# Layer 3's convolution computed beside the next image's first attention, two rows of the image at a time

## The chip, the cores and the metric

The kernel runs on one core of one Trainium2 chip. The metric is the device time of one execution over all eight images, in microseconds (us); lower is better.

## The reference

Eight images of 56 x 56 pixels and 256 channels pass four layers, each of the form x = x + layer(group_norm(x)):

```python
x = x + L0(gn(x))   # attention in 7 x 7 regions of 64 pixels: each region picks 4 regions,
                    # each query keeps the 32 best of 256 scores; plus a depthwise 3 x 3 ("lepe")
x = x + L1(gn(x))   # five diffusion steps with depthwise 3 x 3 gates
x = x + L2(gn(x))   # attention in 8 x 8 windows of 49 pixels, windows weighted by a learned gauss
x = x + L3(gn(x))   # full 3 x 3 convolution, 256 -> 256 channels, weights reduced to their sign:

def L3(x, w):
    wb = jnp.sign(jnp.clip(w.astype(float16).astype(float32), -1.0, 1.0))
    return conv_general_dilated(x, wb, (1, 1), 'SAME')
```

gn takes mean and variance over the whole image in 32 groups of channels. Layer 3 of one image and layer 0 of the next have nothing to do with each other.

## The kernel before

The program is written out by hand for each engine, with semaphores (`Stage`) between them; each engine runs its instructions in the order of the text. One image is done after the other (`Fori(0, B)`), through: load and transpose to channels on partitions (`res`, L1835, L1860, L1902), group norm (`dve_gn`, `act_gn`, into the padded image `xnp`), layer 0 (`*_project`, `*_attend0`, `*_output`), layer 1, layer 2, layer 3 with the store.

**The first attention** (`attend0`) goes through 49 regions. VectorE finds the 32 best scores of each query with MAX8 and MATCH_REPLACE8 (L1440, L1444), 32 instructions a region, on scores in `sc_sb`, which has two buffers: the scores of region r+2 can be copied in (ScalarE, L1023) when region r's exponentials are done. When VectorE has finished a region (`topped`), ScalarE makes the exponentials (L1029 to L1031), POOL subtracts (L1655), TensorE transposes (`turn`, L632), ScalarE copies (L1035), TensorE multiplies by the values (`values`, L639). TensorE's order in region r is: the last `values` of r-1, `turn_out` of r-2 (L650, L651, which hands the finished region back), the scores of r+2 (L622), then four times `turn` and `values`. ScalarE's order is: last copy of r-1, scores' copy, copy of `turn_out` (L1039), then four times exponentials and copies. The depthwise convolution of layer 0 (`lepe`, L658) is put into this: two or three of its nine taps stand in each region, after the second `turn`, as the tables `SECOND_HALF` and `FIRST_HALF` say, in bank 7.

```python
for j in range(TILES):
    turn(r, j)
    if j > 0:
        ...
        values(r, s, v, j - 1)
    if j == 1 and ahead:
        lepe(*ahead)
```

**Layer 3** (`pe_layer3`, `act_layer3`, `dve_layer3`, `act_store`, `sp_store`) splits the normed image into three bf16 parts whose sum is the FP32 value (ScalarE L1013, L1016; VectorE L1403, L1407), over the whole image, then does seven chunks of eight rows: 3 parts x 9 taps x 2 halves of the input channels x 2 of the output channels = 108 matmuls (L903) with the weights `w3s` as the stationary operand and 448 pixels moving; VectorE adds `res` (L1414), TensorE transposes back (L918), ScalarE copies (L1197), SP stores (L535). Nothing else runs meanwhile but the load of the next image, which SP issues (L1790) before the stores.

## Time and profile before

| | |
|---|---|
| time, median of 3 runs | 14879.65 us (14867.69 to 14896.05) |
| the profiled execution's own time | 14882.4 us |
| its span, from the first to the last instruction | 14880.4 us |
| busy: TensorE, its weight loads | 12206.5 us (82%), 7470.9 us (50%) |
| busy: VectorE, ScalarE, POOL | 9907.0 (67%), 5236.6 (35%), 4454.7 us (30%) |
| granted TensorE clock, mean | 0.824 |
| HBM | read 496.89 MB, written 179.85 MB, 45 GB/s |

PE is TensorE, PEld its weight loads, DVE VectorE, ACT ScalarE, SPq the DMA queue of SyncE. A row of the trace tells in brackets how long the engine stood idle before it and whose end released it. The granted clock is 1.0 at 2.4 GHz and 0.5 at 1.2 GHz. Busy shares are means over stages with different limits, so the stages of one image (the third, from 3618 to 5468 us) are looked at one by one.

### The profile page before, as it was taken

The page shows a single profiled execution, that of the slowest core. Times are in us where ns is not written, and L with a number is a line of the kernel's source. Part 1 is how long each engine was busy: PE and PEld are TensorE (multiplying, and loading weights), DVE is VectorE, ACT ScalarE, POOL GpSimd, SP SyncE. Part 2 cuts the span into 40 slices and gives each one's busy share as a digit, 9 for nine tenths or more (in the row PEclk, how much of TensorE's full clock was granted, in tenths as well). Part 3 has the DMA queues.
Part 4 walks back from the last instruction along what each step waited for, and adds up shares of the span by engine and source line. Part 5 has one row for each costly group of instructions (what it writes and reads, how often), then busy time and mean ns, then how long its engine had stood idle before and what let it go on. Part 6 is the DMA issues. An engine that isn't in the chain of part 4 may idle for free. (4 is left out here: it accounts for less than half of the span.)

```text
span 14880.4 us, 271328 instructions
## 1 busy us (share of the span) xinstructions
PE 12206.5 (82%) x76960; PEld 7470.9 (50%) x76960; DVE 9907.0 (67%) x27760; ACT 5236.6 (35%) x14307; POOL 4454.7 (30%) x5717
## 2 busy tenths in 40 slices
PE   6788887889878887788977889778897798977989
PEld 3455644556445564455644556445564455644556
DVE  5976359763597636976369763697626975279752
ACT  3632236322363223632146321462214622146221
POOL 1233312333123331243312433124331243312433
PEclk8789787897878978789787997879978799777997
DMA  2100411004110041100421003210132101321013
GB/s 72 51 6 19 98 58 50 4 21 96 58 50 3 26 92 60 50 1 27 92 60 49 1 30 89 62 47 1 34 86 62 46 1 37 83 64 44 1 39 83
DMA packets 1099249, 688.39 MB, mean 46 GB/s; under 512 B 583778, under 2 KB 1041650, under 8 KB 1098354
## 3 DMA queue, kind: packets, MB, share of 16 engines
q1 hardware_dynamic: 1032818, 574.39, 14.4%
q0 software_dynamic: 65536, 103.01, 2.6%
q8 instruction: 446, 7.31, 0.2%
q14 instruction: 449, 3.68, 0.1%
HBM read 496.89 MB, written 179.85 MB: 45 GB/s over the span
## 5 line engine op out<-in xcount | busy, mean ns | idle before, releaser
L1444 DVE MATCH_REPLACE8 scratch<-scratch 128x256 f32<-128x256 f32 x6272 | 2495.7, 410 | 0.0
L1440 DVE MAX8 scratch<-scratch 128x8 f32<-128x256 f32 x6272 | 2184.7, 411 | 172.1 <-ACT scratch L1023 171.7
L1655 POOL TENSOR_TENSOR scratch<-scratch 128x256 f32<-128x256 f32 x1568 | 1141.4, 728 | 3775.4 <-ACT scratch L1031 3775.4
L632 PE MATMUL bank<-mat,scratch 128*128 128x128 f32 x3136 | 865.8, 369 | 1207.0 <-POOL scratch L1655 1062.5
L658 PE MATMUL bank<-vpad,diag 128*128 (+1 forms) x2016 | 1424.9, 864 | 7.4 <-ACT scratch L958 7.4
L632 PEld LDWEIGHTS bank<-mat,scratch 128*128 128x128 f32 x3136 | 434.3, 177 | 1834.7 <-issue 1381.3
L1599 DVE TENSOR_TENSOR scratch<-scratch,bank 128x2240 f32<-128x2240 f32 x448 | 1112.7, 2484 | 288.2 <-ACT scratch L1142 153.6
L521 POOL DMA_DIRECT2D scratch<-v_dram x2048 | 1067.5, 521 | 742.3 <-issue 339.0
L1035 ACT ACTIVATE scratch<-bank 128x256 f32<-128x256 f32 x1568 | 599.5, 382 | 1158.5 <-PE bank L632 1111.1
L858 PEld LDWEIGHTS bank<-scratch 98*128 98x128 f32 x4096 | 884.5, 328 | 166.1 <-issue 166.1
L858 PE MATMUL bank<-scratch 98*128 98x49 f32 x4096 | 924.7, 412 | 29.2 <-issue 18.5
L1277 DVE TENSOR_SCALAR scratch<-bank,bias 128x392 f32<-128x392 f32 (+1 forms) x360 | 232.1, 652 | 996.5 <-PE bank L593 989.6
L639 PE MATMUL bank<-scratch 128*64 128x32 f32 x12544 | 817.0, 259 | 90.8 <-ACT scratch L1035 63.8
L903 PE MATMUL bank<-vpad,w3s 128*128 (+1 forms) x4032 | 796.3, 358 | 88.8 <-ACT vpad L1013 88.8
L773 PE MATMUL bank<-scratch,mat 128*128 128x448 f32 x1120 | 573.9, 596 | 344.7 <-DVE scratch L1599 275.8
L639 PEld LDWEIGHTS bank<-scratch 128*64 128x64 f32 x12544 | 634.5, 171 | 428.8 <-issue 299.4
L1142 ACT ACTIVATE scratch<-bank 128x448 f32<-128x448 f32 x336 | 182.9, 544 | 1849.2 <-PE bank L785 1849.2
L658 PEld LDWEIGHTS bank<-vpad,diag 128*128 128x128 f32 x2016 | 555.5, 298 | 495.4 <-issue 473.2
L1030 ACT ACTIVATE scratch<-scratch 128x256 f32<-128x256 f32 x1568 | 784.8, 500 | 0.0
L1031 ACT ACTIVATE scratch<-scratch 128x256 f32<-128x256 f32 x1568 | 782.5, 499 | 0.0
L1414 DVE TENSOR_TENSOR scratch<-res,bank 128x448 f32<-128x448 f32 x112 | 64.6, 618 | 1055.2 <-PE bank L903 1055.2
L1592 DVE TENSOR_TENSOR scratch<-scratch,xnp 128x1120 f32<-128x1120 f32 x224 | 423.3, 1928 | 351.9 <-ACT scratch L1146 351.9
(232 smaller groups left out, 23475.5 us busy)
## 6 DMA issues: line engine op xcount, KB each, us to landing
scratch<-k_dram SPq DMA_DIRECT2D x1568, 64.0 KB, 1.9
scratch<-v_dram SPq DMA_DIRECT2D x1568, 64.0 KB, 2.1
scratch<-v_dram POOLq DMA_DIRECT2D x2048, 49.0 KB, 2.3
scratch<-k_dram SPq DMA_DIRECT2D x1024, 49.0 KB, 2.1
diag_g<-k_dram SPq DMA_DIRECT2D x1024, 49.0 KB, 2.1
scratch<-in_x SPq DMA_DIRECT2D x63, 448.0 KB, 7.5
q_dram<-scratch SPq DMA_DIRECT2D x56, 448.0 KB, 2.5
k_dram<-scratch SPq DMA_DIRECT2D x56, 448.0 KB, 3.1
```

The source lines that it names most:

```text
L521: pool.dma_start(v2g[TOK2 * (t % 2):TOK2 * (t % 2) + TOK2, s, i, t // 2], v2_dram[bass.ds(ids[i * TOPK + t], 1)].rearrange("r t c -> (r t) ...
L632: t = pe.transpose(bank[:, 4, c * P:(c + 1) * P], ee[:, j, c * P:(c + 1) * P], ident)
L639: m = pe.matmul(bank[64 * a:64 * a + 64, 5 + s, j * HD:(j + 1) * HD], lhsT=pt[:, j % 2, c, a * 64:a * 64 + 64], rhs=vg[:, v, c, a * P + 32 ...
L658: m = pe.matmul(bank[:, 7, 0:BLK[0]], lhsT=diag[:, t, a, :], rhs=region_view(VP0[:, a, t // 3:t // 3 + H, t % 3:t % 3 + W], 0, row), start ...
L858: m = pe.matmul(bank[:, 4 + s, (2 * a + i) * TOK2:(2 * a + i + 1) * TOK2], lhsT=v2g[0:HK2, v, i, c, a * P:(a + 1) * P], rhs=pt2[0:HK2, s, ...
L903: m = pe.matmul(bank[:, b + o, 0:CHUNK], lhsT=w3s[:, t, q, o::2], rhs=parts[k][:, q, bass.ds(8 * g + t // 3, 8), t % 3:t % 3 + W], start=n ...
L1030: act.activation(er[:, j, :], rem[:, s, j, :], ACT.Exp, bias=nmax[:, s, j:j + 1])
L1031: act.activation(ee[:, j, :], sc_sb[:, s, j, :], ACT.Exp, bias=nmax[:, s, j:j + 1]).then_inc(exped.sem, 1)
L1440: dve.max(best[:, s, j, 8 * k:8 * k + 8], src[:, j]).then_inc(step, 1)
L1444: dve.match_replace(rem[:, s, j], best[:, s, j, 8 * k:8 * k + 8], src[:, j], REMOVED).then_inc(step, 1)
L1599: m = dve.tensor_tensor(prod[p], coef[p], bank[:, p, 0:A1].unsqueeze(1).to_broadcast([P, TERMS, A1]), ALU.mult)
L1655: pool.tensor_tensor(ee[:, j, :], ee[:, j, :], er[:, j, :], ALU.subtract).then_inc(kept.sem, 1)
```

## The change

Layer 3 of an image is no longer a stage. After the last group norm its scale and bias are kept in `gc`, and x stays in `res`; the next image is transposed into `att` (`x_new`), from where SP writes it to `res_dram` (`sp_spill`), and it is fetched into `res` at the end of the attention (`sp_fetch`). During the next image's first attention:

- ScalarE and POOL make the three bf16 parts of the image before, eight rows at a time (`act_first`, `pool_rest`, `act_second`, `pool_third`), seven spans in all: two ahead of region 0, then one each lap of eight regions. Parts 1 and 2 lie interleaved in `xnp`'s place, at 64 pixels a row, part 3 in `diag_g1` and behind `vpad`.
- TensorE makes 28 tiles of two image rows (`pe_tile`), now with the pixels (120 of them, with the 8 between the rows) as the stationary operand and the 256 output channels moving: 54 bf16 matmuls, and four FP32 ones with the identity that add `res`. A third of a tile stands behind each of `values` 0, 1 and 2 of the regions 3 to 7 of a lap (28 tiles: the last lap has three); the regions 1 and 2 of a lap carry a `lepe` block of nine taps each, three by three; region 8 carries nothing. All share bank 7, one job after the other (`side_mm`, `side_evac`).
- ScalarE copies a tile to `tok` at the start of the next region, behind the copy of `turn_out`, and issues its two stores itself.
- The first image's pass computes on zeros; its rows are written again at the end, when the last image's layer 3 is done by itself (`pe_last`, `act_last`).

Gathered values of layer 2 move to `xnp`'s place. The diff, cut to its core:

```diff
+LAP_TILES = 5
+SPANS = H // 8
+JOBS = 2 * R0 + H // 2
+SLOTS = (17, 11)
+PITCH = 64
+PX = (H + 2) * PITCH
+TILE = PITCH + W
...
+xp = xflat.bitcast(BF16).rearrange("p (q n k) -> p q n k", q=2, k=2)
+third = [v.bitcast(BF16) for v in (dg1[:, 0:PX // 2], vpad[:, 2 * PN:2 * PN + PX // 2])]
...
+    sp.wait_ge(*res_out.at(img, 32))
+    sp.wait_ge(*side_mm.at(img, JOBS))
     sp.sem_inc(passed, 1)
+    for q in range(2):
+        sp.dma_start(res[:, q], res_dram[:, q]).then_inc(res_in.sem, 16)
...
-            if j == 1 and ahead:
-                lepe(*ahead)
+            if j > 0 and aside:
+                aside(j - 1)
     def lap(i, first=False, last=False):
+        def aside(n):
+            job = 2 + (2 + LAP_TILES) * i + n - 1
+            if n <= 2:
+                return lambda k: lepe(job, i + 1, n - 1, k)
+            if n <= 2 + LAP_TILES and not (last and n > 5):
+                t = n - 3
+                return lambda k: pe_tile(pe, img, LAP_TILES * i + t, 7, k, job, SPANS if last else i + (2 if t < 3 else 3))
+            return None
         for n in range(1, 2 * VS + 1):
-            if n in SECOND_HALF:
-                ahead = (i + 1, 1, SECOND_HALF[n])
-            else:
-                ahead = None if last else (i + 2, 0, FIRST_HALF[n])
+            done = 2 if first and n <= 3 else 7 * i - 3 if n <= 3 else 7 * i + 4
             region(2 * VS * i + n, n % VS, VS * i + n // 2 + 2, 2 * i + n // VS + 1, second=first and n == 1,
-                   last=last and n >= 2 * VS - 1, ahead=ahead)
+                   last=last and n >= 2 * VS - 1, done=done, aside=aside(n))
...
+def pe_tile(pe, img, tile, b, k, job, spans):
+    o = bank[0:TILE, b, 0:C]
+    if k == 0:
+        pe.wait_ge(*side_evac.at(img, job))
+        pe.wait_ge(*third_made.at(img, spans))
+        pe.sem_inc(passed, 1)
+    for t in range(TAPS):
+        for q in range(2):
+            at = bass.ds((2 * tile + t // 3) * PITCH + t % 3, TILE)
+            x = xp[:, q, at, k] if k < 2 else third[q][:, at]
+            m = pe.matmul(o, lhsT=x, rhs=w3s[:, t, q, :], start=(k, t, q) == (0, 0, 0), stop=(k, t, q) == (2, TAPS - 1, 1))
+    if k == 0:
+        for y in range(2):
+            for q in range(2):
+                pe.matmul(bank[PITCH * y:PITCH * y + W, b, q:C:2], lhsT=res[:, q, bass.ds((2 * tile + y) * W, W)], rhs=ident, start=False, stop=False)
+    if k == 2:
+        m.then_inc(side_mm.sem, 1)
...
+def act_first(act, img, g):
+    act.wait_ge(*res_done.at(img, 0))
+    act.wait_ge(*third_made.at(img, g))
+    act.wait_ge(*edges_made.at(img, 1))
+    act.sem_inc(passed, 1)
+    act.activation(xrest, res[:, :, bass.ds(g * CHUNK, CHUNK)].rearrange("p q (y x) -> p q y x", x=W), ACT.Identity, bias=gc[:, 1:2], scale=gc[:, 0:1])
+    act.drain()
+    act.activation(xp_rows(g, 0), xrest, ACT.Copy).then_inc(first_made.sem, 1)
+def act_second(act, img, g):
+    act.wait_ge(*rest_made.at(img, g + 1))
+    act.activation(xp_rows(g, 1), xrest, ACT.Copy).then_inc(second_made.sem, 1)
+def act_tile(act, img, of, i, t, b, job):
+    s = t % 2
+    act.wait_ge(*side_mm.at(img, job + 1))
+    act.wait_ge(*y_out[s].at(img, 32 * ((3 - s) * i + t // 2)))
+    act.activation(tok[s][0:TILE], bank[0:TILE, b, 0:C], ACT.Copy).then_inc(side_evac.sem, 1)
+    act.wait_ge(*side_evac.at(img, job + 1))
+    act.sem_inc(passed, 1)
+    for y in range(2):
+        act.dma_start(out[of, bass.ds(2 * (LAP_TILES * i + t) + y, 1)].rearrange("y x c -> (y x) c"), tok[s][PITCH * y:PITCH * y + W]).then_inc(y_out[s].sem, 16)
...
+        if aside:
+            aside()
...
+    act_first(act, img, 0)
+    act_second(act, img, 0)
+    act_first(act, img, 1)
     region(0, 0, first=True)
-    evac_lepe(1, 0)
+    act_second(act, img, 1)
     def lap(i, first=False, last=False):
+        def aside(n):
+            job = 2 + (2 + LAP_TILES) * i + n - 1
+            if 1 <= n <= 2:
+                return lambda: evac_lepe(job, i + 1, n - 1)
+            if 3 <= n <= 2 + LAP_TILES and not (last and n > 5):
+                return lambda: act_tile(act, img, (img + B - 1) % B, i, n - 3, 7, job)
+            return None
         for n in range(1, 2 * VS + 1):
-            region(2 * VS * i + n, n % 2, second=first and n == 1, last=last and n >= 2 * VS - 1, before_last=last and n == 2 * VS)
-            if n == max(SECOND_HALF):
-                evac_lepe(i + 1, 1)
-            if n == max(FIRST_HALF) and not last:
-                evac_lepe(i + 2, 0)
+            region(2 * VS * i + n, n % 2, second=first and n == 1, last=last and n >= 2 * VS - 1, before_last=last and n == 2 * VS, aside=aside(n - 1))
+            if n == 1 and not last:
+                act_first(act, img, i + 2)
+            if n == 3 and not last:
+                act_second(act, img, i + 2)
...
+        dve.tensor_copy(gc[:, :], gm[:, 3:5])
+        dve.drain().then_inc(res_done.sem, 1)
+        return
...
+    pool_rest(pool, img, 0)
+    pool_third(pool, img, 0)
+    pool_rest(pool, img, 1)
+    region(0)
+    pool_third(pool, img, 1)
+    with pool.Fori(0, LAPS - 1) as i:
+        for n in range(1, 2 * VS + 1):
+            region(2 * VS * i + n)
+            if n == 1:
+                pool_rest(pool, img, i + 2)
+            if n == 3:
+                pool_third(pool, img, i + 2)
...
+def pool_rest(pool, img, g):
+    pool.wait_ge(*first_made.at(img, g + 1))
+    pool.tensor_tensor(xrest, xrest, xp_rows(g, 0), ALU.subtract).then_inc(rest_made.sem, 1)
+def pool_third(pool, img, g):
+    pool.wait_ge(*second_made.at(img, g + 1))
+    for q in range(2):
+        m = pool.tensor_tensor(part_rows(third[q], g), xrest[:, q], xp_rows(g, 1)[:, q], ALU.subtract)
+    m.then_inc(third_made.sem, 1)
...
+        sp_spill(sp, img)
         sp_project(sp, img, 0)
         sp_gather0(sp, img)
+        sp_fetch(sp, img)
         sp.sem_inc(passed, 1)
         sp_project(sp, img, 1)
         sp_gather2(sp, img)
         sp.wait_ge(*out2_evac.at(img, NP2))
         sp.sem_inc(passed, 1)
+        for s in range(2):
+            sp.wait_ge(*y_out[s].at(img, 32 * SLOTS[s]))
+            sp.sem_inc(passed, 1)
         load((img + 1) % B)
-        sp_store(sp, img)
...
         pe_gn(pe, img, 3)
-        pe_layer3(pe, img)
+    pe_last(pe)
...
         act_gn(act, img, 3)
-        act.wait_ge(*xn_v.at(img, 4))
-        act.wait_ge(*xn_a.at(img, 4))
-        act_layer3(act, img)
-        act_store(act, img)
+    act_last(act)
...
-    dve.memset(xnp[:, :, :, :], 0.0)
+    dve.memset(xflat[:, :], 0.0)
+    dve.memset(res[:, :, :], 0.0)
+    dve.memset(gc[:, :], 0.0)
```

On TensorE, region 3 of the first lap before (L632 is `turn`, L639 `values`, L658 a tap of `lepe`, L650 and L651 `turn_out`):

```order
L632 MATMUL bank<-mat,scratch 128x128 x4
L639 MATMUL bank<-scratch 64x32 x4
L658 MATMUL bank<-vpad,diag 128x448 x3
L632 MATMUL bank<-mat,scratch 128x128 x2
L639 MATMUL bank<-scratch 64x32 x4
L632 MATMUL bank<-mat,scratch 128x128 x2
L639 MATMUL bank<-scratch 64x32 x8
L650 MATMUL bank<-att,mat 128x128
L651 MATMUL bank<-mat,scratch 128x128
```

and the same region in the change (L656 is `turn`, L663 `values`, L936 and L940 `pe_tile`):

```order
L656 MATMUL bank<-mat,scratch 128x128 x4
L663 MATMUL bank<-scratch 64x32 x4
L929 REGISTER_ALU
L936 MATMUL bank<-w3s,xnp 120x256 x18
L940 MATMUL bank<-mat,res 56x128 x4
L656 MATMUL bank<-mat,scratch 128x128 x2
L663 MATMUL bank<-scratch 64x32 x4
L936 MATMUL bank<-w3s,xnp 120x256 x18
L656 MATMUL bank<-mat,scratch 128x128 x2
L663 MATMUL bank<-scratch 64x32 x4
L936 MATMUL bank<-w3s,diag_g 120x256
L936 MATMUL bank<-w3s,vpad 120x256
```

The last two rows come nine times in turn; then follow `values` and `turn_out`. Three taps have become 54 bf16 matmuls and four FP32 ones, in three places, the last of them ahead of `turn_out`.

On ScalarE, the end of that region and the start of the next, in the change (L1094 the copy of a `turn`, L1082 of scores, L1098 of `turn_out`, L1054 and L1058 `act_tile`, L1088 to L1090 the exponentials):

```order
L1094 ACTIVATE scratch<-bank 128x256
L1081 REGISTER_ALU
L1082 ACTIVATE scratch<-bank 128x256
L1097 REGISTER_ALU
L1098 ACTIVATE att<-bank 128x2x64
L1053 ISA
L1054 ACTIVATE scratch<-bank 120x256
L1058 ISA
L1058 DMA out_x<-scratch 56x256
L1058 ISA
L1058 DMA out_x<-scratch 56x256
L1088 ACTIVATE scratch<-scratch 128x32
```

Before, the exponentials follow the copy of `turn_out` at once.

## Rows read from the trace of the kernel before

**Rows 1.** Two stages: window, length, busy PE, PEld, DVE, ACT, POOL, clock, DMA

```profile
3618.70:3787.70 169.00, 152.56 (x812) 80.02 (x812) 25.01 (x21) 23.17 (x20) 7.01 (x1) 0.95 0.07 20
...
3908.00:4519.00 611.00, 442.43 (x3192) 248.07 (x3190) 583.26 (x2507) 363.47 (x1240) 142.65 (x196) 0.73 0.18 49
```

**Rows 2.** Groups of the first attention, 3908 to 4519: busy, mean ns, idle before

```profile
L1444 DVE MATCH_REPLACE8 scratch<-scratch 128x256 f32<-128x256 f32 x784 | 311.7, 409 | 0.0
L1440 DVE MAX8 scratch<-scratch 128x8 f32<-128x256 f32 x784 | 272.8, 410 | 21.3 <-ACT scratch L1023 21.2
...
L1655 POOL TENSOR_TENSOR scratch<-scratch 128x256 f32<-128x256 f32 x196 | 142.7, 728 | 471.7 <-ACT scratch L1031 471.7
```

**Rows 3.** Timeline around one hand-back: start, length, engine, line, idle before

```profile
4161.27 0.44 PE L632 MATMUL bank<-mat,scratch 128*128 128x128 f32 x2
...
4162.65 0.48 PE L650 MATMUL bank<-att,mat 128*128 x2
...
4163.49 0.28 ACT L1039 ACTIVATE att<-bank 128x128 f32 x1 [1.09 <-PE bank L651]
...
4165.80 0.43 PE L632 MATMUL bank<-mat,scratch 128*128 128x128 f32 x2 [1.79 <-POOL scratch L1655]
...
4166.27 0.38 ACT L1035 ACTIVATE scratch<-bank 128x256 f32<-128x256 f32 x1 [0.30 <-PE bank L632]
...
4167.89 3.90 PE L658 MATMUL bank<-vpad,diag 128*128 x6
...
4171.63 0.38 PE L632 MATMUL bank<-mat,scratch 128*128 128x128 f32 x2
...
4172.48 0.44 PE L632 MATMUL bank<-mat,scratch 128*128 128x128 f32 x2
```

**Rows 4.** Two windows at half clock, columns as in rows 1

```profile
4153.80:4160.50 6.70, 6.23 (x19) 2.96 (x18) 6.70 (x29) 3.39 (x12) 1.92 (x3) 0.51 0.18 49
...
4167.40:4170.70 3.30, 3.30 (x12) 1.94 (x13) 3.30 (x15) 2.26 (x8) 1.45 (x2) 0.51 0.31 86
```

**Rows 5.** Timeline of TensorE where no lepe stands, at half clock

```profile
4480.80 0.80 PE L650 MATMUL bank<-att,mat 128*128 128x128 f32 x2
...
4492.65 0.80 PE L650 MATMUL bank<-att,mat 128*128 128x128 f32 x2
```

**Rows 6.** Timelines of TensorE: layer 3 full and half clock, its loads, FP32 projections

```profile
3650.59 13.96 PE L903 MATMUL bank<-vpad,w3s 128*128 x72
...
3630.80 0.15 PEld L903 LDWEIGHTS bank<-vpad,w3s 128*128 128x128 bf16 x1 [0.23 <-issue]
...
L903 PEld LDWEIGHTS bank<-att,w3s x108: 96/97/98, 3643.5 to 3692.5; 128*128 128x128 bf16 x108
...
3850.23 0.19 PEld L593 LDWEIGHTS bank<-xnp,w0t 128*128 128x128 f32 x1 [0.24 <-issue]
```

**Rows 7.** Timeline of layer 0's projection: FP32, 64 columns loaded

```profile
3851.94 1.04 PE L606 MATMUL bank<-mat,scratch 128*64 128x128 f32 x8
```

**Rows 8.** Timeline of the second attention, at half clock

```profile
5300.55 3.49 PEld L858 LDWEIGHTS bank<-scratch 98*128 98x128 f32 x16 [0.56 <-issue]
```

**Rows 9.** Timelines of all engines where layer 3 begins and ends, and its start in the last image

```profile
3618.70 0.20 ACT L932 ACTIVATE gm<-gm 128x1 f32<-128x1 f32 x1 [3.44 <-DVEq L1232]
...
3589.71 4.25 SPq L1790 DMA_DIRECT2D scratch<-in_x  x7
...
3787.74 8.32 PE L1835 MATMUL bank<-mat,scratch 112*128 112x112 f32 x56 [5.90 <-DMA out_x<-scratch]
...
14711.44 0.20 ACT L932 ACTIVATE gm<-gm 128x1 f32<-128x1 f32 x1 [3.44 <-DVEq L1232]
```

**Rows 10.** Single lines: durations min/median/max in ns, time to landing; mean of a group

```profile
L1790 SPq DMA_DIRECT2D scratch<-in_x x63: 337/350/1673, 86.6 to 14685.2; - x63
...
DMA to landing us min/median/max: 3.5/7.5/12.1
...
L1885 DVE MEMSET xnp<- 128x6728 f32 x1 | 5.7, 5665 | 1.5 <-issue 1.5
```

More of the change, by code:

```diff
@@ L409, in build_blocks @@
         w3_made = stage("w3_made", 0)
[L410 to L413 removed]
+        first_made = stage("first_made", SPANS)
+        rest_made = stage("rest_made", SPANS)
+        second_made = stage("second_made", SPANS)
+        third_made = stage("third_made", SPANS, 1)
+        res_out = stage("res_out", 32)
+        res_in = stage("res_in", 32)
         diag_made = [stage(f"diag_made{k}", 1) for k in range(4)]
@@ L651, in turn_out, with lepe, region @@
                 pe.matmul(bank[:, 4, 2 * P:3 * P], lhsT=osb[:, :, :].rearrange("p j d -> p (j d)"), rhs=ident, start=False, stop=True).then_inc(o_turned.sem, 1)
-            def lepe(row, a, taps, wait=True):
-                if taps[0] == 0:
-                    pe.wait_ge(*lepe_evac.at(img, 2 * row + a))
-                for t in taps:
+            def lepe(job, row, a, third):
+                if third == 0 and not (isinstance(job, int) and job == 0):
+                    pe.wait_ge(*side_evac.at(img, job))
+                    pe.sem_inc(passed, 1)
+                for t in range(3 * third, 3 * third + 3):
                     m = pe.matmul(bank[:, 7, 0:BLK[0]], lhsT=diag[:, t, a, :], rhs=region_view(VP0[:, a, t // 3:t // 3 + H, t % 3:t % 3 + W], 0, row),
                                   start=t == 0, stop=t == TAPS - 1)
-                if taps[-1] == TAPS - 1:
-                    m.then_inc(lepe_mm.sem, 1)
-            def region(r, v, nth_next, nth, first=False, second=False, last=False, ahead=None):
+                if third == 2:
+                    m.then_inc(side_mm.sem, 1)
+            def region(r, v, nth_next, nth, first=False, second=False, last=False, done=2, aside=None):
                 s = v % 2
@@ L697, in pe_attend0 @@
             pe.sem_inc(passed, 1)
-            lepe(0, 0, range(TAPS))
+            for k in range(3):
+                lepe(0, 0, 0, k)
             pe.wait_ge(*kq_in[0].at(img, 80))
@@ L701, in pe_attend0 @@
                 score(0, 0, j)
-            lepe(0, 1, range(TAPS))
+            for k in range(3):
+                lepe(1, 0, 1, k)
             pe.wait_ge(*kq_in[1].at(img, 80))
@@ L705, in pe_attend0 @@
                 score(1, 1, j)
-            region(0, 0, 2, 1, first=True, ahead=(1, 0, range(TAPS)))
+            region(0, 0, 2, 1, first=True)
             lap(0, first=True)
-            with pe.Fori(1, LAPS - 1) as i:
+            for i in range(1, LAPS - 1):
                 lap(i)
@@ L930, in act_gn, with pe_last @@
+        def pe_last(pe):
+            for t in range(H // 2):
+                for k in range(3):
+                    pe_tile(pe, B, t, 6 + t % 2, k, max(t - 1, 0), min((2 * t + 2) // 8 + 1, SPANS))
         def act_gn(act, img, n):
@@ L1039, in out_evac, with evac_lepe, region @@
                 act.activation(att[:, :, bass.ds(r * TOK0, TOK0)], bank[:, 4, 2 * P:3 * P].rearrange("p (a t) -> p a t", a=2), ACT.Copy).then_inc(o_evac.sem, 1)
-            def evac_lepe(row, a):
-                act.wait_ge(*lepe_mm.at(img, 2 * row + a + 1))
-                act.activation(att[:, a, bass.ds(row * BLK[0], BLK[0])], bank[:, 7, 0:BLK[0]], ACT.Identity, bias=lepe_b[:, a:a + 1]).then_inc(lepe_evac.sem, 1)
-            def region(r, s, first=False, second=False, last=False, before_last=False):
+            def evac_lepe(job, row, a):
+                act.wait_ge(*side_mm.at(img, job + 1))
+                act.activation(att[:, a, bass.ds(row * BLK[0], BLK[0])], bank[:, 7, 0:BLK[0]], ACT.Identity, bias=lepe_b[:, a:a + 1]).then_inc(side_evac.sem, 1)
+            def region(r, s, first=False, second=False, last=False, before_last=False, aside=None):
                 if not first:
@@ L1651, in pool_attend0, with region @@
         def pool_attend0(pool, img):
-            with pool.Fori(0, REG0) as r:
+            def region(r):
                 for j in range(TILES):
@@ L1930, in _ @@
                 pool.memset(vpad[:, :], 0.0)
+                pool.memset(dg1[:, 0:PX // 2], 0.0)
                 pool.drain()
@@ L1940, in _ @@
                 pool_gather2(pool, img)
+            pool.wait_ge(*res_done.at(B, 0))
+            pool.memset(vpad[:, 2 * PN:2 * PN + PX // 2], 0.0)
+            pool.memset(dg1[:, 0:PX // 2], 0.0)
+            pool_edges(pool, xflat.rearrange("p (q y x) -> p q y x", q=2, x=PITCH))
+            for g in range(SPANS):
+                pool_rest(pool, B, g)
+                pool_third(pool, B, g)
 _BN1 = [f"L1_conv_{n}_{k}" for n in ("g", "g1", "out") for k in ("gamma", "beta", "mean", "var")]
```

214 lines of the change are left out of this document (94 added, 120 removed).

## The prediction

> **What bounds the kernel now.** I read the busy times by stage first. Of the third image, 611 us are the first attention and 169 are layer 3 with its store [rows 1]. In layer 3 TensorE is busy 152.6 of 169 us and its granted clock is 0.95: the stage is bound by TensorE. In the attention VectorE is busy 583 of 611 us, TensorE's clock is 0.73, and the costly lines are VectorE's MAX8 and MATCH_REPLACE8, whose only waits are the first ones of the stage [rows 1, 2]. Two starts of TensorE's hand-back of a region stand 11.85 us apart [rows 5] and 583/49 regions is 11.9: a region costs 12.0 us and VectorE sets it. So the change moves work from a stage that it fills alone to one where TensorE has gaps. What has to be asked is how long the gaps are, and whether anything waits behind the work put into them.
>
> **The loop that lies under VectorE's.** A region has a ring through three engines. TensorE gives region r-2 back (L650, L651), ScalarE copies it out (L1039) and only then starts the exponentials (L1029 to L1031), POOL subtracts (L1655), and TensorE transposes (L632) [rows 3]. What TensorE does beside `turn` and `values` stands in this ring before L650, so it adds to it one to one. Today it isn't the bound. Its length at full clock: L650 to the first L632 4162.65 to 4165.80, 3.15 us; from there to the end of the first `values` 4167.89, 2.09; second half 4171.63 to 4172.48, 0.85, and 4161.27 to 4162.65, 1.38 [rows 3]. Sum 7.5 us, in a period of 12.0. So 4.5 us a region are free at full clock.
>
> **What a tile costs.** A tile is 54 bf16 matmuls of 256 columns and 4 FP32 ones with 56 columns loaded. The bf16 matmuls of 448 columns come 13.96/72 = 0.194 us apart at full clock, and 0.15 + 0.23 = 0.38 at half [rows 6]; 256 columns are 256/448 of that, 0.111 and 0.217. Each FP32 matmul is two records; the nearest row has 64 columns loaded, 128 moving, 8 in 1.04 us [rows 7], so 8 records are 1.04. Tile: 54 x 0.111 + 1.04 = 7.0 us at full clock, 54 x 0.217 + 2.1 = 13.8 at half. On ScalarE the tile's copy has the shape of L1035 (0.38) and its two DMA issues are bounded by nothing and by SP's 0.35 each [rows 3, 10]; I take SP's, since it is the same kind of instruction. With the wait for its own copy (0.1) this is 1.2 us, and it stands in the ring too, between L1039 and the exponentials. Ring with a tile at full clock: 7.5 + 7.0 + 1.2 = 15.7 us. With a lepe block: nine taps of two records 0.43 apart [rows 6], 7.7, and its copy 0.64: 15.8. Both exceed 12.0. Seven of eight regions of a lap carry one of them, so **the ring replaces VectorE as the bound**.
>
> The spacing of 0.111 supposes that a load hides behind the matmul before it. The loads of L858 follow one another 3.49/16 = 0.218 us apart with no idle while 49-column matmuls lie between them [rows 8], so loads and matmuls overlap and the longer sets the pace; the load row of layer 3, of 128 bf16 columns, is 0.097 [rows 6], under 0.111. I take 0.111; the sum of the two, 0.208, is the other end and rival 3.
>
> The Trainium skill (TensorE: Matmul & The Clock Gate, Weight-path perf modes) says that the fast weight load needs 128 columns of a type other than FP32, so the change's 120 columns would lose it; the same page (LDWEIGHTS) gives a load as its columns divided by 1.2 in ns, by which 120 columns take 100 ns, an estimate. The trace before has no bf16 load of 120 columns to hold it against. By this rule the sum is the same where loads hide, since 100 is still under 111, but with a tenth of margin.
>
> **The clock.** In each region today the clock falls once, after the gap before L632, for 6.7 or 3.3 us, with TensorE busy 6.2 and 3.3 of them, and rises again once lepe taps have run densely: two of these spells are shown, with full clock between them [rows 4]. After the change the gap is longer (2.4 + 1.2, of which scores fill 0.7), so it falls once a region still. What is lost is half of the busy part of a spell: 3.1 or 1.65 us. I take 1.8, near the short spell, as a tile gives TensorE three dense stretches a region. Period of a loaded region: 15.7 + 1.8 = **17.5 us**; bounds 16.6 and 18.8.
>
> **The sum.** Per image six laps of seven loaded regions and one free one: 6 x (7 x 17.5 + 12.0 - 8 x 12.0) = 231; the last lap has two tiles fewer, -11: the attention grows by 220 us. Eight images: **+1760**. Removed per image, from the last group norm's coefficient (ACT L932 at 3618.70) to the next image's first transposes (3787.74): 169.0, and for the last image 14711.44 to the end of the span at 14880.4, 169.0 [rows 9]: **-1352**. Added once, at the end: the parts of the first eight rows, three copies of 896 columns on ScalarE at L1035's 0.38/256, 1.3 each, and two subtractions on POOL at L1655's 728/256 ns, 2.55 each, 9 us [rows 2, 3]; 28 tiles x 7.0 = 197; half clock at the start 2.6; last copy and store 3: **+212**. VectorE's first memset grows by 6968 columns at 5665/6728 ns, in front of everything [rows 10]: +6. Total against the profiled execution's 14882.4 (2.7 above the median of 14879.65): 14882.4 + 1760 - 1352 + 212 + 6 = 15508; on the median **15505 us**, 4.2% slower. A measurement of this kernel can tell about 0.2% from no change. The point of no change is 8g = 1135, g = 142, a period of 15.55 us.
>
> **What I cost at nothing.** The next image's load is issued from 3589.71 in 4.25 us and lands within 12.1 [rows 9, 10], before 3618.7; without the removed stage its cover is just 13 us over, and a later landing would show at the first transposes. The store of res in two DMAs (3.2 MB, as much as that load) goes ahead of layer 0's q and k stores on SP, which need the group norm and the first projections first. Its fetch waits for the last tile, in region 45, and has three regions and the tail, 40 us, until the output needs it; if it took all of its 16 us bare, +128 in all. POOL's subtractions are 5.1 us once a lap on an engine busy 2.9 of 12 [rows 2]; ScalarE's three copies a lap (3.9 us) delay the last transposes of regions 1 and 3, inside the bounds of the period. VectorE's removed subtractions and adds lay beside TensorE. POOL's memset of `vpad` (7.0 us, its busy time [rows 1]) grows by a quarter and lies beside the transposes, group norm and first projection. The edge memsets at the start fit beside the first region.
>
> **Rivals.** (1) *The clock hardly falls*, because TensorE is now busy nearly all the time: against it, the gap in the ring that makes it fall today remains. Period 15.7: g = 6 x 25.9 - 7 = 148, 14930 us. (2) *Faster*: the full clock, and ScalarE's copy and issues cost the ring nothing, because SP's 0.35 isn't what ScalarE pays and the copy slips in while L651 ends. Period 14.6, under 15.55: g = 104, 14880 + 832 - 1352 + 217 = 14580. For it: ScalarE idles before L1039 [rows 3]; against: the copy stands behind L1039 in its queue. (3) *Loads don't hide*: spacing 0.111 + 0.097, 5.2 us more a tile: g = 220 + 28 x 5.2 = 366, 16680 (8 x 146 more). (4) *Low clock for most of a loaded region*: in the region from 4480.80 to 4492.65, with no dense work in it, `turn_out` takes 0.80 against 0.48 at full clock [rows 3, 5], so the clock stays low there, and the FP32 matmuls of 56 columns could thin out the first stretch. With the forecast's 1.8 us of loss grown to 4.3, between it and a tile wholly at half clock (6.8 more), the period is 20, g = 320, 16300. (5) *The tiles wait for their parts* so that the change doesn't do what it says: the parts are made a lap ahead by order; it could cost only at the start, and I fold it into the range.
>
> **Chances.** Forecast 0.70 (15220 to 15920 by the period's bounds), rival 1 0.07 (around 14930, half of it within 0.2%), rival 2 0.08, rival 3 0.05, rival 4 0.10. The range takes the forecast and rival 4: 15050 to 16400, and leaves out rivals 1 to 3, 0.2. Faster 0.08, same 0.03, slower 0.89.
>
> **What would show it.** In the profile after: the attention stage near 830 us an image; VectorE's MAX8 waiting for ScalarE's copy of scores some 35 us a lap, 1900 us in all instead of 172; regions of 17 to 18 us in loaded places and 12 to 13 in the free one; TensorE's clock in the stage 0.78 to 0.85; tile matmuls 0.11 us apart at full clock; transposes of the next image following the coefficient within 2 us; a tail near 210 us. If regions stay at 12 to 14 us the ring was misread; if the spacing is 0.2 rival 3 holds.

## The result and the profile after

The changed kernel takes 15448.36 us (median of 4 runs, 15436.59 to 15457.60), the kernel before 14880.97 on the same chip: a ratio of 1.0378, 95% interval 1.0364 to 1.0393. The forecast was 15505, slower. The profiled execution took 15436.59 us; its span, from the first to the last instruction, is 15434.9 us, 554.5 more than before.

Two rows of its page: the busy times, and MAX8, the instruction with which VectorE's search for the 32 best scores begins, with the idle time ahead of it over the whole program.

```profile
PE 12602.6 (82%) x86088; PEld 8551.1 (55%) x86088; DVE 9776.1 (63%) x27618; ACT 5367.1 (35%) x14596; POOL 4735.1 (31%) x5984
...
L1486 DVE MAX8 scratch<-scratch 128x8 f32<-128x256 f32 x6272 | 2185.7, 411 | 1838.2 <-ACT scratch L1082 1838.2
```

The same row of the page before:

```profile
L1440 DVE MAX8 scratch<-scratch 128x8 f32<-128x256 f32 x6272 | 2184.7, 411 | 172.1 <-ACT scratch L1023 171.7
```

MAX8 waited 172 us for ScalarE's copy of the scores before and waits 1838 now. That growth, 1666 us, is nearly the whole growth of the eight attentions (1709 us), so VectorE has stopped being what ends a region. The attention of the third image (from the first lepe matmul to the first of the output) and the last stage of the program, in the columns of [rows 1]:

```profile
4001.30:4825.80 824.50, 621.96 (x4928) 440.25 (x4928) 588.89 (x2511) 398.73 (x1289) 169.03 (x221) 0.77 0.15 45
15225.97:15434.90 208.93, 188.31 (x1736) 177.91 (x1736) 0.55 (x3) 35.87 (x50) 30.48 (x27) 0.94 0.05 17
```

Measured between the same two points, the attention before was 612.1 us. VectorE is as busy as it was (589 against 583, [rows 1]) in a stage that is 212 us longer; TensorE is busy 622 us, at a clock of 0.77.

The next view is TensorE's timeline around the hand-back of two regions with a tile (L674 and L675 are `turn_out`, L646 the scores, L656 `turn`, L663 `values`, L936 a tile's matmuls, L940 its residual):

```profile
4206.97 0.49 PE L674 MATMUL bank<-att,mat 128*128 128x128 f32 x2
...
4223.62 0.49 PE L674 MATMUL bank<-att,mat 128*128 128x128 f32 x2
...
4224.27 0.69 PE L646 MATMUL bank<-scratch 32*64 32x256 f32 x16
4228.68 0.68 PE L656 MATMUL bank<-mat,scratch 128*128 128x128 f32 x2 [3.73 <-POOL scratch L1704]
4229.93 0.66 PE L656 MATMUL bank<-mat,scratch 128*128 128x128 f32 x2 [0.56 <-ACT scratch L1094]
4230.52 0.65 PE L663 MATMUL bank<-scratch 128*64 128x32 f32 x8
4231.10 3.70 PE L936 MATMUL bank<-w3s,xnp 128*120 128x256 bf16 x18
4234.72 0.66 PE L940 MATMUL bank<-mat,res 128*56 128x128 f32 x8
...
4236.04 2.18 PE L936 MATMUL bank<-w3s,xnp 128*120 128x256 bf16 x18
...
4241.20 0.49 PE L674 MATMUL bank<-att,mat 128*128 128x128 f32 x2
```

These regions take 16.65 and 17.58 us where 11.85 stood before [rows 5]. Over the whole stage the regions with a tile take 17.1 us on the mean and those with a lepe block 17.1 as well (16.1 to 17.7 together), the free ones 11.3 to 13.1, but for the last two of the stage (9.7 and 10.4). Before, all regions took about 12. So the 28 tile regions make up roughly 145 of the 212 us, and the lepe blocks, gathered into 12 regions, roughly 62. Two things are to be seen in the rows. TensorE stands idle for 3.73 us behind the scores, waiting for POOL, in a region whose length is set by the ring that begins and ends at TensorE. And the first 18 matmuls behind that gap take 3.70 us, the next 18 2.18: the clock has fallen in the gap. Two windows, the half-clock stretch behind the gap and the stretch after it, with the clock as the third number from the end:

```profile
4228.60:4234.80 6.20, 5.56 (x32) 4.63 (x34) 5.05 (x23) 3.63 (x13) 2.17 (x3) 0.54 0.18 51
4234.80:4241.20 6.40, 6.40 (x73) 5.59 (x73) 1.92 (x8) 1.32 (x4) 0.00 (x0) 1.00 0.01 3
```

What ScalarE does in the gap (L1098 hands the region out, L1054 copies the tile out, L1058 issues its two stores, L1088 is the first exponential):

```profile
4224.47 0.28 ACT L1098 ACTIVATE att<-bank 128x128 f32 x1 [2.91 <-PE bank L675]
4224.74 0.38 ACT L1054 ACTIVATE scratch<-bank 120x256 f32<-120x256 f32 x1
4225.44 0.98 ACTq L1058 DMA_DIRECT2D out_x<-scratch  x2
4226.53 0.32 ACT L1088 ACTIVATE scratch<-scratch 128x32 f32<-128x32 f32 x1 [1.41 <-issue]
```

The tile's copy and stores hold the exponentials back by 1.79 us, from 4224.74 to 4226.53.

### The profile page after: what moved, and what is told of

Read it like the earlier page. It is cut to its first block and busy times, and to the rows that moved or that the text cites. A ratio compares the mean times of both kernels' runs of the same rounds, so it can differ in the third digit from the quotient of the medians.

```text
span 15434.9 us, 286448 instructions
## 1 busy us (share of the span) xinstructions
PE 12602.6 (82%) x86088; PEld 8551.1 (55%) x86088; DVE 9776.1 (63%) x27618; ACT 5367.1 (35%) x14596; POOL 4735.1 (31%) x5984
## 5 line engine op out<-in xcount | busy, mean ns | idle before, releaser
L656 PE MATMUL bank<-mat,scratch 128*128 128x128 f32 x3136 | 878.6, 375 | 1547.7 <-POOL scratch L1704 1339.7
L656 PEld LDWEIGHTS bank<-mat,scratch 128*128 128x128 f32 x3136 | 427.4, 179 | 2050.7 <-issue 1585.7
L936 PE MATMUL bank<-w3s,xnp 128*120 128x256 bf16 x9072 | 1427.8, 327 | 18.8 <-POOL vpad L1748 18.8
L936 PEld LDWEIGHTS bank<-w3s,xnp 128*120 128x120 bf16 x9072 | 1299.9, 167 | 47.5 <-issue 24.0
L540 POOL DMA_DIRECT2D xnp<-v_dram x2048 | 1062.4, 519 | 727.8 <-PE bank L892 319.8
L1094 ACT ACTIVATE scratch<-bank 128x256 f32<-128x256 f32 x1568 | 598.1, 381 | 1811.1 <-PE bank L656 1756.9
L683 PE MATMUL bank<-vpad,diag 128*128 128x448 f32 x2016 | 1066.7, 677 | 6.2 <-ACT scratch L981 6.2
L892 PEld LDWEIGHTS bank<-scratch,xnp 98*128 98x128 f32 x4096 | 883.0, 327 | 163.6 <-issue 163.6
L892 PE MATMUL bank<-scratch,xnp 98*128 98x49 f32 x4096 | 923.4, 412 | 26.9 <-issue 16.2
L663 PEld LDWEIGHTS bank<-scratch 128*64 128x64 f32 x12544 | 619.7, 167 | 417.8 <-issue 385.9
L663 PE MATMUL bank<-scratch 128*64 128x32 f32 x12544 | 802.9, 255 | 27.3 <-ACT scratch L1094 27.3
L1090 ACT ACTIVATE scratch<-scratch 128x256 f32<-128x256 f32 x1568 | 784.0, 500 | 0.0
L683 PEld LDWEIGHTS bank<-vpad,diag 128*128 128x128 f32 x2016 | 434.0, 229 | 406.2 <-issue 392.5
L617 PE MATMUL bank<-xnp,w0t 128*128 (+1 forms) x1344 | 614.1, 615 | 54.0 <-ACT xnp L957 40.7
```

What stands on the lines that cost most here:

```text
L540: pool.dma_start(v2g[TOK2 * (t % 2):TOK2 * (t % 2) + TOK2, s, i, t // 2], v2_dram[bass.ds(ids[i * TOPK + t], 1)].rearrange("r t c -> (r t) ...
L656: t = pe.transpose(bank[:, 4, c * P:(c + 1) * P], ee[:, j, c * P:(c + 1) * P], ident)
L663: m = pe.matmul(bank[64 * a:64 * a + 64, 5 + s, j * HD:(j + 1) * HD], lhsT=pt[:, j % 2, c, a * 64:a * 64 + 64], rhs=vg[:, v, c, a * P + 32 ...
L683: m = pe.matmul(bank[:, 7, 0:BLK[0]], lhsT=diag[:, t, a, :], rhs=region_view(VP0[:, a, t // 3:t // 3 + H, t % 3:t % 3 + W], 0, row), start ...
L892: m = pe.matmul(bank[:, 4 + s, (2 * a + i) * TOK2:(2 * a + i + 1) * TOK2], lhsT=v2g[0:HK2, v, i, c, a * P:(a + 1) * P], rhs=pt2[0:HK2, s, ...
L936: m = pe.matmul(o, lhsT=x, rhs=w3s[:, t, q, :], start=(k, t, q) == (0, 0, 0), stop=(k, t, q) == (2, TAPS - 1, 1))
```

## The experiments

The theory to be tested: a region is bound by the ring from TensorE over ScalarE and POOL back to TensorE, with the clock's fall in the gap on top. Its rivals: TensorE's amount of work sets the time wherever it stands; the making of the three parts on ScalarE and POOL sets it; or the tiles' rest does (residual, copy, stores). All kernels are edits of the changed kernel. Each ratio is to the kernel before, run beside that version (its medians were 14880.97 to 14892.49 us). The attention is the third image's, between the two points used above. The runs e3, e4, e8 and e11 leave a part of the convolution out, so their output is not that of layer 3; they serve for their time alone.

| run | edit | median, us | ratio to before (95%) | attention, us |
|---|---|---|---|---|
| before | | 14880.97 | 1 | 612.1 |
| change | | 15448.36 | 1.0378 (1.0364 to 1.0393) | 824.5 |
| e1_gap | first third into the gap | 14094.05 | 0.9465 (0.9449 to 0.9481) | 655.1 |
| e2_stores_later | stores behind the first exponentials | 15265.60 | 1.0251 (1.0233 to 1.0268) | 803.5 |
| e3_two_parts | 36 of 54 bf16 matmuls a tile | 15052.07 | 1.0107 (1.0090 to 1.0124) | 780.9 |
| e4_two_matmuls | 2 of 54 | 14383.54 | 0.9659 (0.9643 to 0.9675) | 705.2 |
| e5_dummy_in_gap | 18 useless matmuls in the gap | 15053.32 | 1.0113 (1.0096 to 1.0130) | 779.5 |
| e6_parts_twice | part-making twice | 15614.14 | 1.0491 (1.0473 to 1.0508) | 841.7 |
| e7_gap_and_stores | e1 and e2 | 13923.92 | 0.9356 (0.9340 to 0.9372) | 633.5 |
| e8_gap_two_parts | e1 and e3 | 14225.84 | 0.9560 (0.9544 to 0.9576) | 679.2 |
| e9_split_parts | one part-making copy a region | 15461.23 | 1.0384 (1.0370 to 1.0398) | 824.0 |
| e10_gap_stores_split | e1, e2 and e9 | 13907.20 | 0.9340 (0.9328 to 0.9353) | 633.2 |
| e11_two_matmuls_dummy | e4 and e5 | 13961.51 | 0.9375 (0.9359 to 0.9391) | 649.6 |

**e1_gap.** The same matmuls; in `region` of `pe_attend0` the first third of the `aside` (the tile or lepe block that is put into a region) stands ahead of the first `turn`.

```diff
+                if aside:
+                    aside(0)
                 for j in range(TILES):
                     turn(r, j)
...
-                    if j > 0 and aside:
-                        aside(j - 1)
+                    if 0 < j < 3 and aside:
+                        aside(j)
```

> Only the place of the thirds changes: the first third of a tile or lepe block stands behind the scores, ahead of the region's first transposes, where TensorE now idles 3.7 us for POOL; the other two follow one step earlier. Ring theory: a third (2.0 us, with its residual 3.0) leaves the ring, and TensorE's clock falls less often. Loaded period from 17.3 to between 14.3 (clock loss as now) and 12.7; the attention from 824 to 640-700 us, the time from 15448 to 14250-14450 us, faster than before the change. Rival, TensorE's amount of work at its granted clock is the bound and not the place: attention over 790 us, time over 15200. Rival, the part-making or the DMAs hold the region: no change.

14094 us, below the range expected for the time and 5.3% below the kernel before. The attention, 655 us, lies inside the 640 to 700 that were named for it; 14250 was drawn too high for that. TensorE's timeline of one region:

```profile
3850.50 0.49 PE L674 MATMUL bank<-att,mat 128*128 128x128 f32 x2
...
3852.14 2.15 PE L938 MATMUL bank<-w3s,xnp 128*120 128x256 bf16 x18 [0.32 <-ACT scratch L1056]
3854.22 0.66 PE L942 MATMUL bank<-mat,res 128*56 128x128 f32 x8
3855.55 0.43 PE L656 MATMUL bank<-mat,scratch 128*128 128x128 f32 x2 [0.67 <-POOL scratch L1706]
...
3863.23 0.49 PE L674 MATMUL bank<-att,mat 128*128 128x128 f32 x2
```

The idle time ahead of `turn` has gone from 3.73 to 0.67 us, and the region takes 12.73 us. The stage, and MAX8 over the program:

```profile
3668.50:4323.60 655.10, 536.23 (x4928) 381.49 (x4928) 591.46 (x2511) 398.93 (x1289) 169.59 (x221) 0.90 0.20 57
```

```profile
L1488 DVE MAX8 scratch<-scratch 128x8 f32<-128x256 f32 x6272 | 2185.2, 411 | 470.4 <-ACT scratch L1084 469.4
```

The clock holds (0.90 over the stage, 0.77 before the edit), and MAX8 waits 469 us for the scores instead of 1838. The same number of instructions takes 170 us less of the stage; the rival that TensorE's amount of work sets the time falls.

**e2_stores_later.** `act_tile` ends with the copy, and a new `act_store` (the wait for the copy, the two issues) stands behind `exps(r, s, 0)`:

```diff
                 for j in range(TILES):
                     exps(r, s, j)
+                    if j == 0 and store:
+                        store()
```

> ScalarE's wait for its copy and its two DMA issues of a tile move from ahead of the region's exponentials to behind the first of them, where ScalarE waits for POOL and TensorE anyway; the tile's copy stays. Ring theory: 2 x 0.332 + 0.1 = 0.75 us less in each of 28 regions, 8 x 28 x 0.75 = 170 us: 15280. Rival, the issues are covered by VectorE or by TensorE's own work: 15448 within 30.

15266: 183 us less, where the theory had 170. The attention is 21.0 us shorter, 0.75 for each of 28 tiles. The sum fits better than its parts: the six free regions, whose start also holds a tile's stores, are 1.6 us shorter each, the 28 tile regions 0.44 on the mean. The idle time of 1.41 us that was taken out shows in full only in the free regions.

**e3_two_parts.** `for t in range(TAPS if k != 1 else 0)` in `pe_tile`.

> Leaves out the middle part's 18 matmuls of each tile (the second part of the operand is made and not used). Ring theory: 18 x 0.111 = 2.0 us a tile less at full clock, to 3.9 where they ran at half: 8 x 28 x 2.0 = 450 in the attention, and 28 x 2 = 56 in the tail, which holds the last image: 14950 (14850 to 15050). Rival, the region is bound by ScalarE's or POOL's parts, or by the DMAs: only the tail's 56, 15390.

396 us less, 2 us outside the range. The attention gives 43.6 us, 1.56 a tile instead of 2.0. The rival that TensorE's matmuls don't matter falls. For the missing fifth the trace offers the clock: in most of the stage's middle regions the first 18 matmuls of a tile now take 4.10 us, half clock to their end, where the change has 3.2 to 3.7. No run was made for this fifth alone; e8 shows the same effect at its strongest.

**e4_two_matmuls.** One bf16 matmul stays in the first part and one in the last.

> Leaves out 52 of a tile's 54 bf16 matmuls; the parts, the residual, the tile's copy and stores stay. Ring theory: a region with a tile falls to 7.5 + 1.2 + 1.3 = 10 us at full clock, under VectorE's 12.0, so VectorE bounds it again, and only the 12 lepe regions stay long: attention 612 + 12 x 5.5 = 680; tail 209 - 28 x 5.5 = 55: about 14150. Rival, part-making, DMAs or the copy's place cost it: attention stays over 780 and the time over 15000.

14384, a miss by 230 us: the attention stayed at 705, not 680, and that is most of it (25 us, eight times). Its windows and TensorE's timeline:

```profile
3767.10:4472.30 705.20, 516.11 (x3528) 296.60 (x3529) 588.26 (x2511) 397.79 (x1289) 169.03 (x221) 0.61 0.18 53
```

```profile
3990.23 0.80 PE L674 MATMUL bank<-att,mat 128*128 128x128 f32 x2
...
3996.00 0.68 PE L656 MATMUL bank<-mat,scratch 128*128 128x128 f32 x2 [3.45 <-POOL scratch L1704]
...
4003.69 0.80 PE L674 MATMUL bank<-att,mat 128*128 128x128 f32 x2
```

The clock is at 0.61. `turn_out` takes 0.80 us in nearly all tile regions but a lap's first, the value at half clock [rows 5]. A tile region takes up to 13.5 us (12.8 on the mean) with next to no convolution in it. I had worked out its ring at full clock. The lepe regions take 17.1 us, as in the change, so the lepe blocks cost what they cost without the tiles.

**e5_dummy_in_gap.** Ahead of the first `turn`, 18 matmuls of weights by weights into the part of bank 7 that the job then overwrites:

```diff
+            def dummy(job):
+                pe.wait_ge(*side_evac.at(img, job))
+                pe.sem_inc(passed, 1)
+                for t in range(TAPS):
+                    for q in range(2):
+                        pe.matmul(bank[0:TILE, 7, 0:C], lhsT=w3s[:, t, q, 0:TILE], rhs=w3s[:, t, q, :], start=True, stop=True)
```

> The thirds stay in their places; 18 more bf16 matmuls of the tile's shape, from weights alone and into the bank's part that the job overwrites, go into the gap ahead of the region's first transposes. They are work for nothing. Clock theory: the gap is what makes TensorE's clock fall, so the dummies keep it up and the attention gets shorter although TensorE does more: 1.4 to 1.8 us in 42 regions, 15448 to between 14850 and 14980; the stage's granted clock from 0.77 to 0.9. The gain of the moved thirds (170 us an image, 4.0 us a loaded region) would then be 2.65 of work out of the ring and about 1.4 of clock. Rival, the clock falls for another reason: the dummies at half clock (4 us) overrun the gap of 3.7: 15448 to 15650.

15053: 395 us less with 720 more matmuls in the stage, though 70 us short of what I expected. The stage:

```profile
3908.20:4687.70 779.50, 652.80 (x5649) 491.02 (x5649) 588.72 (x2511) 398.94 (x1289) 169.55 (x221) 0.88 0.17 48
```

Its regions show why the gain is smaller (L693 are the dummies, L945 the tile):

```profile
4105.28 0.49 PE L674 MATMUL bank<-att,mat 128*128 128x128 f32 x2
...
4119.36 0.49 PE L674 MATMUL bank<-att,mat 128*128 128x128 f32 x2
...
4121.01 2.15 PE L693 MATMUL bank<-w3s 128*120 128x256 bf16 x18 [0.32 <-ACT scratch L1063]
4124.42 0.43 PE L656 MATMUL bank<-mat,scratch 128*128 128x128 f32 x2 [1.27 <-POOL scratch L1713]
...
4126.17 2.18 PE L945 MATMUL bank<-w3s,xnp 128*120 128x256 bf16 x18
...
4134.76 0.49 PE L674 MATMUL bank<-att,mat 128*128 128x128 f32 x2
```

```profile
4260.41 0.49 PE L674 MATMUL bank<-att,mat 128*128 128x128 f32 x2
...
4265.48 0.43 PE L656 MATMUL bank<-mat,scratch 128*128 128x128 f32 x2 [1.27 <-POOL scratch L1713]
...
4267.23 3.84 PE L945 MATMUL bank<-w3s,xnp 128*120 128x256 bf16 x18
...
4277.48 0.49 PE L674 MATMUL bank<-att,mat 128*128 128x128 f32 x2
```

The second and the third region have the same work and the same gaps (1.27 us). In one the clock stays up: 15.40 us. In the other it falls once, its first 18 matmuls take 3.84 instead of 2.18 us, and it lasts 17.07. So the ring with a tile is 15.4 us at full clock, and one fall costs 1.67. Of the 28 tile regions nine take 15.4 us or less and nineteen 16.5 to 17.7: the dummies keep the clock up in a third of them only, hence the shortfall. The region from 4105.28 to 4119.36, where a lepe block's copy and no store stands ahead of the exponentials, takes 14.08.

**e6_parts_twice.** Each of ScalarE's three copies and POOL's last subtractions is issued again behind a drain.

> Every operation that makes the parts (three copies of 896 columns on ScalarE, a subtraction of two halves on POOL's third part) is issued twice with a drain between, the first subtraction once. Adds 4 us of ScalarE and 2 of POOL a lap. Ring theory: the copies stand behind a region's last exponentials where TensorE has a third of a tile to do, so less than half of them shows: up to +100 us, 15450 to 15550. Rival, the part-making stands in the ring in full and was a good part of the loss: 6 laps x 4 us x 8 = +190 or more, 15640.

15614, between the two: the attention grows by 17.2 us for some 28 us of added ScalarE time (seven groups by three copies of 1.13 to 1.28, and the drains). Part-making does stand in the ring, for about 0.6 of ScalarE's added time; I had said less than half. POOL's doubled subtractions, some 13 us in the stage, came with the same edit, and no run separates the two.

**e7_gap_and_stores.** 

> Both edits together: the first third in the gap and the stores behind the first exponentials. With the thirds moved the attention is 655 us, 1.0 us a loaded region over VectorE's 12. If the ring is still the bound it falls by the stores' 0.75 x 28 = 21 us to 635, and the time from 14094 to 13925. If VectorE bounds most regions by now, under 8 us an image: 14030 or more.

13924, where the ring gave 13925, and 633.5 us of attention where it gave 635. The windows of its attention:

```profile
3618.20:4251.70 633.50, 533.92 (x4928) 381.32 (x4928) 589.95 (x2511) 398.84 (x1289) 169.72 (x221) 0.90 0.20 59
```

VectorE is busy 590 of 633 us, its MAX8 waits 287 us in the whole program, and tile regions take 11.7 to 12.8 us. This version is 6.4% below the kernel before.

**e8_gap_two_parts.** 

> The thirds moved, and the middle part's 18 matmuls left out as in the run with two parts. There they were worth 396 us. Now, if VectorE has become the bound of the full-clock regions, they are worth at most what the attention is over 12.0 a region (28 x 1.0 x 8 = 230, and 40 in the tail), and as TensorE then has a hole in its third third the clock may fall more often: 13850 to 14100. If TensorE still sets every region: 13700.

14226, above both of my forecasts: with a third of the convolution left out it is 132 us *slower* than e1. From its timeline and windows:

```profile
3890.20 0.44 PE L656 MATMUL bank<-mat,scratch 128*128 128x128 f32 x2 [1.30 <-POOL scratch L1706]
...
3891.03 0.47 PE L938 MATMUL bank<-w3s,diag_g 128*120 128x256 bf16 x1
```

```profile
3709.30:4388.50 679.20, 525.38 (x4424) 366.52 (x4424) 589.97 (x2511) 395.80 (x1289) 169.14 (x221) 0.84 0.19 55
```

Where the middle part stood, TensorE now waits 1.30 us for POOL, and the last part's matmuls then start at half clock (0.42 us each, 0.27 in e1). Tile regions take 13.4 us on the mean instead of 12.5, which is the whole difference of the two attentions (24 us). I had named the risk, but had not thought that it could outweigh the work saved.

**e9_split_parts.** Of the copies behind a lap's region 1, the second goes behind region 2:

```diff
-                        act_first(act, img, i + 2)
+                        act_first(act, img, i + 2, whole=False)
+                    if n == 2 and not last:
+                        act_head(act, img, i + 2)
```

> The change as it is, but of a lap's three part-making copies on ScalarE, which stand 2, 0, 1 behind its first three regions, one stands behind each of regions 1, 2 and 3; POOL's first subtraction follows behind region 2. Issuing them twice cost 17 us an attention for 28 us of added ScalarE time, 0.6 of it. Theory, the part beyond ScalarE's slack of about 2 us behind a region's last exponentials is what shows: 1.3 + 0.1 us less behind region 1, nothing more elsewhere, at 0.6: 5 laps x 0.8 x 8 = 35 us, 15410. Rival, each copy delays its region in full wherever it stands: 15448 within 15.

15461: no change. The 35 us of the theory did not come: the slack that it supposed does not show, and spreading the three copies gains nothing. The rival's forecast holds, but not all that it says is shown: by e6 a copy costs 0.6 of its length and not the whole.

**e10_gap_stores_split.** 

> All three edits of places: first third in the gap, stores behind the first exponentials, part-making copies one a region. From 13924: if the second copy behind region 1 still stands in the ring, 5 laps x 1.3 x 8 = 50 us less at most, 13870; if VectorE bounds these regions by now, nothing: 13924 within 15.

13907 against e7's 13924; the two were not run side by side, the intervals of their ratios overlap, and the attentions are 633.2 and 633.5. No difference is shown.

**e11_two_matmuls_dummy.** 

> The kernel with 2 of a tile's 54 bf16 matmuls, and the 18 dummies in the gap as well. With the 2 alone the attention was 705 us where 680 was expected, and its tile regions took 13.2 to 13.5 us with TensorE at half clock all through. Clock theory: the dummies lift the clock, a tile region's ring falls under VectorE's 12.0, and the attention to 612 + 12 lepe regions x 2 to 4 = 635 to 660: 14383 less 8 x 45 to 70, 13825 to 14025. Rival, something of the tile's rest (its residual, copy, stores, the parts) holds 13.3 whatever the clock: 14383 or more.

13962 us: 422 less than e4, for 18 useless matmuls in each of the 40 loaded regions:

```profile
3660.10:4309.70 649.60, 513.35 (x4249) 338.60 (x4249) 587.03 (x2511) 395.57 (x1289) 169.52 (x221) 0.82 0.19 57
```

The clock rises from 0.61 to 0.82. Tile regions fall from 12.8 to 11.6 us on the mean, lepe regions from 17.1 to 15.3. So it was the clock that held e4 up; the tile's residual, copy and stores fit under VectorE's 12 us once it is up.

## Why the prediction was right, step by step

Against the profiled execution the forecast was 15508 and the measurement 15437, 71 us less: the attentions grew by 51 us less than forecast and the removed stages took 20 us more with them. The two terms left, the tail and the start, miss by 3 us each, in opposite directions.

- **The ring replaces VectorE as the bound: right.** MAX8 waits 1838 us (1900 forecast), and moving one third of a job into the ring's gap takes away most of it (e1).
- **Period 17.5 in loaded regions, 12 in free ones: right.** Measured 16.1 to 17.7 (17.1 on the mean) and 11.3 to 13.1. Eight attentions grew by 213.7 us each on average (220 forecast), 1709 us in all (1760).
- **Ring with a tile, 15.7 at full clock: right in sum** (15.40, e5). Its terms miss in both directions. The spacing of the tile's matmuls is 0.109 us (0.111 forecast; 18 begin within 2.0 us). The residual's eight records take 0.66 us (L940, 0.59 to the next matmul) where I had 1.04 from 64-column rows. ScalarE's copy and stores take 1.79 us, not 1.2: a single issue is 0.33, near the 0.35 that I took, but the wait for the copy and the steps between cost 0.6 more. Only part of this reaches the ring's end: taking the wait and the issues out gave 0.75 for each tile (e2).
- **Ring with a lepe block, 15.8: too long.** The second such region of a lap takes 14.7 us where the clock is up and the dummies fill its gap (e5). In the change the lepe regions take 17.1 on the mean, inside the bounds, since the clock's fall comes on top.
- **The clock falls once a region and costs 1.8: right.** 1.67 in e5 (17.07 less 15.40). Rival 1, that it hardly falls, did not come: 0.77 over the stage, a little under the 0.78 to 0.85 that I had named. Nor did rival 4: in the region shown the half clock holds for the 6.2 us behind the gap, not for most of the region.
- **Loads hide: right; rival 3 fell.** The load records of 120 columns and the matmuls:

```profile
L936 PEld LDWEIGHTS bank<-w3s,xnp x9072: 131/137/227, 301.1 to 15429.5; 128*120 128x120 bf16 x198
L936 PE MATMUL bank<-w3s,xnp x9072: 272/273/470, 301.1 to 15429.6; 128*120 128x256 bf16 x198
```

  A load takes 0.137 us, longer than the spacing of 0.109, so loads overlap one another too. 120 columns do lose the quick load: layer 3's of 128 columns took 0.097 [rows 6]. That loss is what the Trainium skill (TensorE: Matmul & The Clock Gate, Weight-path perf modes) states for a column count other than 128, and the trace agrees; the estimate of 100 ns from the page's LDWEIGHTS section was too low, and the measured 137 decides. In the time the loss costs nothing. The same page (Back-to-back issue gap) gives N/2.4 + 2.5 ns at full clock, 109 for 256 columns, for isolated matmuls; for streams of loads and matmuls it states other figures, 131 ns at 512 columns. Here the streams run at the formula's 109, and layer 3's, of 448 columns, took 194 [rows 6], so in this kernel the measurement decides for the formula. Rival 3's price had a slip that changed no chance: its 5.2 us a tile would have lengthened the tail as well, by 146 us.
- **Removed, 1352 us: 1372, with two misses in it.** The span grew by 554.5, the attentions by 1709, the tail is 209 and the start 9 longer; so 1709 + 209 + 9 - 554.5 = 1372 is gone, 171.6 an image. The next image's transposes were to follow the coefficient within 2 us; they follow after 4.3:

```profile
3875.87 0.20 ACT L953 ACTIVATE gm<-gm 128x1 f32<-128x1 f32 x1 [3.39 <-DVEq L1295]
...
3880.17 2.14 PE L1930 MATMUL bank<-mat,scratch 112*128 112x112 f32 x10 [5.49 <-issue]
```

  The load is not what they wait for. It was issued from 3846.41, its data had landed by 3862, and from there to the transposes no DMA moved any data but 0.07 MB of instructions. The row names no one that TensorE waited for, so the cause of these 4.3 us stays open.

  Against this, the stretch from the attention's end to the coefficient is 11 us shorter in image 3 (948.8 to 937.6 us), most of it in layer 1, where I forecast nothing. No run looked for its cause.
- **Tail 212: 208.9, by luck, since two errors cancel.** The first tile begins 17.6 us after the coefficient, not 9, for I had left out POOL's clearing of the parts' borders and a wait in it:

```profile
15225.97 0.20 ACT L953 ACTIVATE gm<-gm 128x1 f32<-128x1 f32 x1 [3.44 <-DVEq L1295]
...
15234.57 0.29 POOL L1735 MEMSET xnp<- 128x116 f32 x1 [4.06 <-issue]
...
15243.54 4.07 PE L936 MATMUL bank<-w3s,xnp 128*120 128x256 bf16 x18 [18.77 <-POOL vpad L1748]
```

  From there 28 tiles take 191.4 us, with the start at half clock and the last store in it, where I had 197 + 2.6 + 3.
- **Part-making inside the bounds of the period: right in the sum, but taken too lightly.** No tile waits for its parts but the first of the tail. POOL's 896-element subtraction is 1.78 us (2.55 forecast). By e6 the part-making may cost some 0.6 of its 26 us a stage (seven groups of three copies), about 15 us an image. This is an estimate from the doubled copies, with POOL's share in it; the copies themselves were never taken out.
- **Memset +6: +8.8.** The memsets themselves are 5.9 us longer (6.25 and 5.29 where 5.67 stood), as forecast; the first lepe matmul comes at 219.6 instead of 210.8.
- **Rival 2 (faster, 14580) did not come.** It needed a loaded period under 15.55, the point of no change, and named the stores and the clock as the way there. Neither the stores (e2) nor the clock (e5) alone gets there; the place of one third does (12.7, e1). The two together were not run: their gains of 183 and 395 us, if they add, would just make up the loss of 567.

## What to carry over

Work put beside another stage is free only if it stands where the engine is idle. Here TensorE had 4.5 us a region free; the job was put behind the gap and not into it, so the gap stayed and the job's full length was added, 3.8% slower. The same instructions with their first third ahead of the wait gave 5.3% faster, and with the stores out of the ring 6.4%. Before moving work beside another stage, find the ring that returns to the same engine and ask on which side of its wait the work falls. And a count of matmuls doesn't order two versions when their clocks differ (e8 has fewer than e1, at 0.84 against 0.90, and is slower): check the granted clock in the stage before crediting a removed matmul.

## What was not expected of the hardware

- Adding work made the kernel faster twice: 720 useless matmuls a stage took 395 us off (e5, clock 0.77 to 0.88) and 422 us off (e11, 0.61 to 0.82). Taking a third of the convolution out made it 132 us slower (e8 against e1, clock 0.90 to 0.84). The Trainium skill (TensorE: Matmul & The Clock Gate, HAM oscillation) describes loops whose pause in every turn puts the clock down again each time. The changed kernel agrees where a pause of 3.73 us stands in a region (18 matmuls in 3.70 us, then 2.18). With the shorter pauses of e5 the clock falls in some turns only: 17.07 and 15.40 us for equal work.
- The clock fell in one region and stayed up in another with the same work and the same idle times of 0.32 and 1.27 us (e5). A fixed price for a gap is thus a mean over regions.
- Two stores issued by ScalarE leave it idle of activations for 1.41 us, though each issue is 0.33: the rest is the wait for its own copy and the steps between.
